# Small loads of a recurrence merged, and half of its product loads issued by ScalarE

## What was changed

The array of betas and the array of a block's own products become one in DRAM (`own`), and phi is laid out with the head first; each is then loaded for all partitions by one transfer that repeats its source, 2 transfers a chunk in place of 16. The 16 product loads of batch 1 leave SyncE: ScalarE issues 8 of them in the third step of a chunk, behind the copy `qs`, and 8 at the end of the fourth, behind the copy `kT`. Before the loop ScalarE issues those of the first two windows.

```diff
@@ build
-        "nbeta": (BATCH * H, SEQ), "kqw": ..., "tab": ...,
-        "gram": ..., "gown": (NCH, BATCH, H, NBL, BL * BL),
-        "phi": (NB, BATCH, H, D), "dec": ...,
+        "kqw": ..., "tab": ...,
+        "gram": ..., "own": (NCH, BATCH, H, OWNW),
+        "phi": (H, NB, BATCH, D), "dec": ...,
@@ normalise_and_transpose, SyncE
-                sp.dma_start(scratch["nbeta"][b * H:(b + 1) * H], beta[:, b * SEQ:(b + 1) * SEQ]).then_inc(stored, 16)
+                sp.dma_start(scratch["own"][:, b, :, NBL * BL * BL:].rearrange("c h t -> h c t"), beta[:, b * SEQ:(b + 1) * SEQ].rearrange("h (c t) -> h c t", t=C)).then_inc(stored, 16)
@@ recurrence, SyncE
             def load_small(c, slot):
-                for iq in range(QD):
-                    part = slice(iq * BH, (iq + 1) * BH)
-                    sp.dma_start(gs[part, slot]..., scratch["gown"][bass.ds(c, 1)]...).then_inc(small_in[slot], 16)
-                    sp.dma_start(bet[part, slot], scratch["nbeta"][:, bass.ds(c * C, C)]).then_inc(small_in[slot], 16)
-                for u in range(BL):
-                    sp.dma_start(phir[u * H:(u + 1) * H, slot]..., scratch["phi"][bass.ds(c * NBL, NBL)]...).then_inc(small_in[slot], 16)
+                src = scratch["own"][bass.ds(c, 1)].rearrange("c b h n -> (c b h) n")
+                sp.dma_start(own[:, slot], src.unsqueeze(0).to_broadcast([QD, BH, OWNW])).then_inc(small_in[slot], 16)
+                src = scratch["phi"][:, bass.ds(c * NBL, NBL)].rearrange("h n b i -> h (n b i)")
+                sp.dma_start(phir[:, slot].rearrange("p k b i -> p (k b i)"), src.unsqueeze(0).to_broadcast([BL, H, NBL * BATCH * D])).then_inc(small_in[slot], 16)
 
             def load_window(k, slot, b):
                 sp.dma_start(kq[:, slot, b]...).then_inc(kq_in[slot][b], 16)
-                for h in range(H):
+                for h in range(H if b == 0 else 0):
                     sp.dma_start(prod[h:P:H, slot, b, h]..., scratch["gram"][bass.ds(k, 1), b, h]...).then_inc(prod_in[slot][b], 16)
@@ recurrence, ScalarE
+            def load_products(k, slot, heads):
+
+                for h in heads:
+                    act.dma_start(prod[h:P:H, slot, 1, h]..., scratch["gram"][bass.ds(k, 1), 1, h]...).then_inc(prod_in[slot][1], 16)
+
@@ turn
                     copy_out(i, s)
+                    if s % NBL == 2 and not skip:
+                        load_products(i * 2 + s // NBL + 2, s // NBL, range(H // 2))
                     if s % 2 == 0 and not skip:
                         act.wait_ge(rows_fill, j + 1)
                         nc.scalar.activation(ET[:]..., Wb[:, 3], ACT.Copy).then_inc(rows_read, 1)
@@
                     if s % 2 == 1 and not skip:
                         keys_turned(j, b)
+                    if s % NBL == 3 and not skip:
+                        load_products(i * 2 + s // NBL + 2, s // NBL, range(H // 2, H))
@@ before the loop
             act.wait_ge(zeroed, ZEROED)
+            for slot in range(2):
+                load_products(slot, slot, range(H))
```

More of the change, by code:

```diff
@@ L21 @@
 TABW = 3 * C + 2 * NBL
+OWNW = NBL * BL * BL + C
 UNITS = 18
@@ L37, in build @@
     more = {
-        "nbeta": (BATCH * H, SEQ), "kqw": (1 + NWIN, P, BATCH, H, 2 * C), "tab": (NCH, P, BATCH, H, TABW),
-        "gram": (NWIN + 3, BATCH, H, BL, UNITS * 2 * BL), "gown": (NCH, BATCH, H, NBL, BL * BL),
-        "phi": (NB, BATCH, H, D), "dec": (BATCH, 1 + NWIN, H, D),
+        "kqw": (1 + NWIN, P, BATCH, H, 2 * C), "tab": (NCH, P, BATCH, H, TABW),
+        "gram": (NWIN + 3, BATCH, H, BL, UNITS * 2 * BL), "own": (NCH, BATCH, H, OWNW),
+        "phi": (H, NB, BATCH, D), "dec": (BATCH, 1 + NWIN, H, D),
     }
@@ L341, in grams_out @@
                                          gsb[part, 0:GK - 1, 2 * C:4 * C]).then_inc(g_stored, 16)
-                gown = scratch["gown"].rearrange("(c q) b h k (u n) -> q c b h k u n", q=4, u=BL)
+                gown = scratch["own"][:, :, :, 0:NBL * BL * BL].rearrange("(c q) b h (k u n) -> q c b h k u n", q=4, k=NBL, u=BL)
                 for q in range(4):
@@ L356, in finish @@
                 sp.wait_ge(r_read, u + 2)
-                sp.dma_start(scratch["phi"].rearrange("(f p) b h i -> p f b h i", p=P)[:, :, b, bass.ds(h, 1)].rearrange("p f h i -> p f (h i)"), rows[:, 0:2]).then_inc(r_stored, 16)
+                sp.dma_start(scratch["phi"][bass.ds(h, 1), :, b].rearrange("h (f p) i -> p (h f) i", p=P), rows[:, 0:2]).then_inc(r_stored, 16)
                 sp.dma_start(scratch["dec"][b, 1 + b:1 + b + NCH, bass.ds(h, 1)].rearrange("k h i -> k (h i)"), rows[0:NCH, 2]).then_inc(r_stored, 16)
@@ L718, in recurrence @@
     BULK = 3
-    SMALL = 16
+    SMALL = 2
+    OWN = NBL * BL * BL
     ZEROED = 13
@@ L736, in recurrence @@
         phir = sb("phir", [P, 2, NBL, BATCH, D])
-        gs = sb("gs", [P, 2, NBL, BL * BL])
-        bet = sb("bet", [P, 2, C])
+        own = sb("own", [P, 2, OWNW])
         ST = sb("ST", [P, BATCH, H, D])
@@ L781, in load_small @@
             def load_small(c, slot):
-                for iq in range(QD):
-                    part = slice(iq * BH, (iq + 1) * BH)
-                    sp.dma_start(gs[part, slot].rearrange("p k n -> p (k n)"), scratch["gown"][bass.ds(c, 1)].rearrange("c b h k n -> (c b h) (k n)")).then_inc(small_in[slot], 16)
-                    sp.dma_start(bet[part, slot], scratch["nbeta"][:, bass.ds(c * C, C)]).then_inc(small_in[slot], 16)
-                for u in range(BL):
-                    sp.dma_start(phir[u * H:(u + 1) * H, slot].rearrange("p k b i -> p (k b) i"), scratch["phi"][bass.ds(c * NBL, NBL)].rearrange("n b h i -> h (n b) i")).then_inc(small_in[slot], 16)
+                src = scratch["own"][bass.ds(c, 1)].rearrange("c b h n -> (c b h) n")
+                sp.dma_start(own[:, slot], src.unsqueeze(0).to_broadcast([QD, BH, OWNW])).then_inc(small_in[slot], 16)
+                src = scratch["phi"][:, bass.ds(c * NBL, NBL)].rearrange("h n b i -> h (n b i)")
+                sp.dma_start(phir[:, slot].rearrange("p k b i -> p (k b i)"), src.unsqueeze(0).to_broadcast([BL, H, NBL * BATCH * D])).then_inc(small_in[slot], 16)
             def load_window(k, slot, b):
                 sp.dma_start(kq[:, slot, b].rearrange("p h n -> p (h n)"), scratch["kqw"][1:][bass.ds(k, 1), :, b].rearrange("k p h n -> p (k h n)")).then_inc(kq_in[slot][b], 16)
-                for h in range(H):
+                for h in range(H if b == 0 else 0):
                     sp.dma_start(prod[h:P:H, slot, b, h].rearrange("p x n -> p (x n)"), scratch["gram"][bass.ds(k, 1), b, h].rearrange("k u n -> u (k n)")).then_inc(prod_in[slot][b], 16)
@@ L976, in keys_turned @@
                 nc.scalar.activation(kT[:, b].rearrange("p g j -> p (g j)"), Wb[:, 2], ACT.Copy, scale=1.0 / D).then_inc(keys_read, 1)
+            def load_products(k, slot, heads):
+                for h in heads:
+                    act.dma_start(prod[h:P:H, slot, 1, h].rearrange("p x n -> p (x n)"), scratch["gram"][bass.ds(k, 1), 1, h].rearrange("k u n -> u (k n)")).then_inc(prod_in[slot][1], 16)
             def turn(i, last):
@@ L1191, in solve @@
                 rL = Eb[:, 1].rearrange("p (t i) -> p t i", t=BL)
-                g = gs[:, slot, blk].rearrange("p (t u) -> p t u", t=BL)
+                g = own[:, slot, blk * BL * BL:(blk + 1) * BL * BL].rearrange("p (t u) -> p t u", t=BL)
                 def error(t):
-                    return link.put(STT(E[:, t], N[:, t], bet[:, slot, blk * BL + t:blk * BL + t + 1], rL[:, t], ALU.mult, ALU.mult))
+                    return link.put(STT(E[:, t], N[:, t], own[:, slot, OWN + blk * BL + t:OWN + blk * BL + t + 1], rL[:, t], ALU.mult, ALU.mult))
                 def carry(t, t2):
```

## The program it belongs to

```python
def step(St, inp):
    kt, qt, vt, at, bt = inp
    Sk = jnp.einsum('bhij,bhj->bhi', St, kt)
    err = Sk - vt
    Sn = at[..., None] * St - (bt[..., None] * err)[..., None] * kt[:, :, None, :]
    ot = jnp.einsum('bhij,bhj->bhi', Sn, qt)
    return (Sn, ot)
```

## The kernel as it stood

| | |
|---|---|
| time of the profiled execution | 6311.25 us |
| its span | 6309.4 us |
| granted TensorE clock, mean | 0.89 |
| PE / DVE / ACT / POOL busy, whole span | 78% / 62% / 33% / 33% |
| PE / DVE / ACT / POOL busy us, 2000 to 4850 us | 2106.07 / 1953.58 / 532.22 / 1860.36 |
| granted clock and DMA share there | 0.85, 0.44 |
| product loads issued by SyncE | 2064, of 9.0 KB |

### Profiler output for the unedited kernel

How to read it: one execution, slowest core, us unless ns; L and a number is a source line. 1 busy time by engine, 2 the same in 40 slices (tenths; PEclk the granted TensorE clock), 3 DMA queues, 4 the chain that set the end, 5 groups by cost and what they waited for, 6 DMA issues and landing times. The chain is left out here.

```text
span 6309.4 us, 106173 instructions
## 1 busy us (share of the span) xinstructions
PE 4918.1 (78%) x31348; PEld 3640.7 (58%) x31348; DVE 3937.7 (62%) x10759; ACT 2070.8 (33%) x3423; POOL 2103.2 (33%) x3081
## 2 busy tenths in 40 slices
PE   2777787777477777777777777777776999999998
PEld 1343343334266666666666666666674666666665
DVE  3688888888477766776776777677672333333333
ACT  2576776667111111111111111111112322333331
POOL 0100000000266666666666766766660000000000
PEclk9888898889688888888888888888888999999999
DMA  0477676777544444444444444444433100111100
GB/s 27 139 143 157 143 156 144 151 150 148 142 126 142 126 135 131 138 128 128 143 125 135 131 137 128 129 142 126 135 122 124 34 19 29 40 41 40 41 21 10
DMA packets 982909, 694.72 MB, mean 110 GB/s; under 512 B 763536, under 2 KB 885536, under 8 KB 973856
## 3 DMA queue, kind: packets, MB, share of 16 engines
q1 hardware_dynamic: 982592, 691.28, 41.2%
HBM read 440.93 MB, written 250.13 MB: 110 GB/s over the span
## 5 line engine op out<-in xcount | busy, mean ns | idle before, releaser
L425 PE MATMUL pj<-xnT,w 128*128 128x512 f32 x2048 | 896.1, 598 | 27.9 <-DMA hmask<-in_mask 15.5
L889 POOL TENSOR_TENSOR ST<-ST,dect 128x1024 f32<-128x1024 f32 x252 | 593.5, 2355 | 703.5 <-DMA dect<-scr_dec 703.5
L647 DVE SCALAR_TENSOR_TENSOR acc<-raw,ph,acc 128x2048 f32<-128x2048 f32 x288 | 671.7, 2351 | 108.6 <-ACT acc L527 101.6
L1027 PE MATMUL Kb<-prod,old 128*128 128x128 f32 x2552 | 404.3, 313 | 364.9 <-issue 364.9
L425 PEld LDWEIGHTS pj<-xnT,w 128*128 128x128 f32 x2048 | 392.1, 193 | 511.4 <-issue 475.7
L1198 DVE SCALAR_TENSOR_TENSOR Nb<-Eb,gs,Nb 128x32 f32<-128x32 f32 x2560 | 571.6, 248 | 63.5
L1027 PEld LDWEIGHTS Kb<-prod,old 128*128 128x128 f32 x2552 | 354.7, 218 | 386.9 <-issue 371.6
L962 ACT ACTIVATE Erow<-Tb 128x256 f32<-128x256 f32 x256 | 98.4, 384 | 1305.8 <-DVE Es L1247 1305.8
L1195 DVE SCALAR_TENSOR_TENSOR Eb<-Nb,bet,Eb 128x32 f32<-128x32 f32 x2048 | 510.9, 249 | 18.2
L936 POOL MEMSET Es<- 128x512 f32 x1 | 0.5, 525 | 1452.4 <-POOLq L253 1452.4
L1102 PE MATMUL Wb<-kq,ST 128*128 128x64 f32 x4064 | 483.5, 272 | 1.2 <-DMA kq<-scr_kqw 1.2
(11 more groups left out here) (231 smaller groups left out, 10039.1 us busy)
## 6 DMA issues: line engine op xcount, KB each, us to landing
dect<-scr_dec SPq DMA_DIRECT2D x252, 512.0 KB, 4.0
scr_tab<-tabs SPq DMA_DIRECT2D x32, 3328.0 KB, 16.1
tabt<-scr_tab SPq DMA_DIRECT2D x64, 1664.0 KB, 7.5
scr_kqw<-kqs SPq DMA_DIRECT2D x32, 2080.0 KB, 12.2
kq<-scr_kqw SPq DMA_DIRECT2D x129, 512.0 KB, 4.4
prod<-scr_gram SPq DMA_DIRECT2D x2064, 9.0 KB
phir<-scr_phi SPq DMA_DIRECT2D x512, 64.0 KB, 3.9
scr_o<-o SPq DMA_DIRECT2D x128, 256.0 KB, 2.2
```

The lines of the kernel that those rows point to most:

```text
L425: last = nc.tensor.matmul(pj[:, n], w[:, hh, k, ORDER[j]], xnT[:, k, t0:t0 + NT], start=(k == 0), stop=(k == KT - 1))
L647: ins = STT(out, raw[:, slot, k:k + SEQ], ph[:, hh, TAPS * which + k:TAPS * which + k + 1], out, ALU.mult, ALU.add)
L889: TT(part, part, dect[:, half], ALU.mult).then_inc(decayed, 1)
L1027: last = nc.tensor.matmul(hub(bank, b), old[:, s % 2, (s - lag) % NBL, b], products(b, s, lag, e), start=first, stop=False)
```

## On the chip

The edit cost 3.6% of the run time.

The kernel became slower: 6531.3 us (6529.85 to 6533.21) against 6305.3 us for the kernel before beside it, ratio 1.0357, 95% interval [1.0339, 1.0374], that is +226 us. The forecast was 6630 us, in a range of 6350 to 6850.

The account below looks back on a forecast made before the run. The prediction took the recurrence's 48.1 us chunks as stretched by SyncE's late decay load, and ScalarE's issues as delaying TensorE: −7.5 + 4.7 + 6.2 + 2.0 = +5.4 us a chunk, +335 us over 62 chunks; 6630 us, range 6350 to 6850.

Parts of the forecast that it names:

- The stretch of the kernel before: Recurrence: the late decay load, idle waits and slower clock lengthen a chunk 7 to 8 us; nearly vanishing, −7.5 us.
- The saving of 20 us a chunk on SyncE: SyncE's queue: sixteen product loads at 0.77 us and fourteen small ones at about 0.5 us leave it each chunk.
- the late decay load issued some 7 us earlier: SyncE's queue: with fewer loads there, the decay load would be issued some 7 us earlier.
- The two delays on ScalarE: ScalarE: eight product loads ahead of `ET` add 4.7 us a chunk, eight ahead of the next step's `qs` 6.2 us.
- 2.0 us for the slower clock: TensorE: clock may be low after idling on ScalarE's copies, 0 to 5 us a chunk, entered as +2.0.
- The sum: Recurrence: −7.5 + 4.7 + 6.2 + 2.0 = +5.4 us a chunk, over 62 chunks +335 us.
- The stores in smaller pieces: Outside the summed chunk terms: counted with startup as the rest, a few us.
- The strongest way to the other side: ScalarE issues a load in 0.2 us or less: −7 us a chunk, about 5900 us; chance of faster 0.19.

## Looking back

### Why the prediction was right

The main cause, shown: the change makes ScalarE issue eight loads ahead of each of two copies for which TensorE waits (`ET` in the third step of a chunk, `qs` in the first step of the next). That adds 10.8 us a chunk, where the rest of the change gives back 7.6. With the same sixteen issues put where ScalarE is idle anyway, the kernel took 5866.9 us in place of 6531.3; with only the eight of the third step put behind `ET`, 6267.3.

**The stretch of the kernel before, put at 7 to 8 us a chunk: 5.9 us in which TensorE waits behind GpSimd and its late decay load, and the slower clock after it.** Right, also in its parts. A chunk took 48.1 us; with the small loads merged and nothing else it took 40.6 (5855.5 us), 7.6 less. Of these, 5.9 us were idle time of TensorE and 1.7 busy time of the same matmuls (35.8 us of a chunk before, 34.1 with the merging alone), at a granted clock of 0.85 and 0.94. With nothing merged, but two decay loads issued ahead of the product loads, it took 40.7 (5869.0 us). With only one of the two moved it took 43.7, since the other became the late one: it is the order, not the number or size of the transfers, that counted. The forecast did not say that the lateness could jump to the next decay load.

**The saving of 20 us a chunk on SyncE, and the late decay load issued some 7 us earlier.** About right in size: in the chunks shown the sixteen product loads of batch 1 took 12.65 us, and the small loads 1.8 in place of 8.0, which makes 18.8; the decay load was issued 5.5 us earlier, counted from the store (17.2 and 22.7). But most of the saving was worth nothing. The batch 1 product loads stood behind the decay load that was late, not ahead of it. Moving them alone made the kernel slower, 6521.5 us. The merging alone would have made the change a gain of 7%.

**The two delays on ScalarE, 4.7 and 6.2 us, and 2.0 us for the slower clock, in all 12.9 us a chunk.** Right in mechanism, too large in size; this is the term that was mis-sized. The whole change's chunk, 51.4 us, less that of the merging alone, 40.6, is 10.8 us. TensorE's busy time in both kernels splits it:

```profile
core 0: us, PE busy (x) PEld busy (x) DVE busy (x) ACT busy (x) POOL busy (x), PEclk, DMA share, GB/s
2500.00:4500.00 2000.00, 1467.08 (x11543) 1323.07 (x11543) 1333.37 (x4992) 348.64 (x780) 1272.17 (x1872) 0.86 0.41 124
```

```profile
2500.00:4200.00 1700.00, 1431.27 (x12420) 1298.12 (x12420) 1413.77 (x5369) 371.97 (x839) 1363.07 (x2009) 0.94 0.52 156
```

The first row is the change, the second the merging alone. A chunk has some 296 matmuls in both. TensorE was busy for 37.7 us of the change's chunk and 34.1 of the other (1467.08/2000 of 51.37, 1431.27/1700 of 40.55), and idle for 13.7 and 6.4. So the delays cost 7.3 us in idle time, where 10.9 had been forecast, and 3.5 in slower matmuls at a granted clock of 0.86 against 0.94, where 2.0 had been put out of 0 to 5. That the total came out only 2.1 too high is in part luck: the two errors go opposite ways.

The idle time was smaller for two reasons. TensorE waited 3.7 us a chunk for `ET` (145.1/39) in place of 4.7, and 5.2 for `qs` in the step shown in place of 6.2: eight issues took 5.79 us of ScalarE where 6.2 had been put, and the first ones run while the copy ahead of them is still at work. And some of TensorE's other waits got shorter: that for GpSimd's `y` was 1.7 us a chunk (65.2/39), and 2.7 with the merging alone (114.8/42). Put one by one, clock included, the issues ahead of `ET` cost 4.3 us a chunk (6267.3 us once they stood behind it) and those ahead of `qs` 6.2.

The Trainium skill, page "DMA: Bandwidth & Descriptors", section "Issuing engines are not separate DMA queues", says that starting transfers from several engines saves only the sequencer's time to start them, "which is usually small relative to the DMA itself". No run contradicts that only issue time is saved. How long a product load takes to land the trace does not show; the small loads of the kernel before, of 4 to 64 KB, landed 3.9 to 6.1 us after their issue, beside which one issue of 0.58 us is small, as the page says. What decided here is that the issues add up (16 loads of 9.0 KB took 12.28 us of SyncE, eight took 5.79 us of ScalarE), and that the issuing engine's own copies stand behind them.

**The sum.** +5.4 us a chunk over 62 chunks, +335 us forecast; measured +3.25 us a chunk from 2500 to 4500 us and +3.4 over the whole recurrence of 64 chunks, in all 215 us, and 6 us ahead of it. The difference is mainly the 2.1 us a chunk of the oversized delays. The stores in smaller pieces were rightly counted among a few us: with the merging alone the first turn of the errors was at 1708.7 us (1707.8 before). What took the 6 us at the start was not isolated: with the move alone the first turn was at 1713.9 us, with all issues in gaps at 1706.6, but with two decay loads earlier and nothing moved also at 1714.7.

**The strongest way to the other side, an issue of 0.2 us or less on ScalarE.** It did not come: ScalarE's issue took 0.574 us, SyncE's of the same load 0.584.

**What the forecast did not see: the two halves do not add.** −451 us for the merging alone and +215 for the move alone make −236 us, but together they are +226. Once the move holds TensorE up in the third step, the late decay load costs nothing (GpSimd waited 6.0 us a chunk for it with the move alone, and TensorE not at all), so the merging has nothing left to give: with it 6531.3 us, without it 6521.5.

### What to carry to other kernels

In these runs a load moved to a compute engine's queue cost that engine its issue time at the very place where it stood in the program. Put such a load where the engine waits for somebody else (behind the copy that others need), and price each place by what the next instruction of that engine releases. On the queue that issues everything, ask which transfer is late and what stands ahead of it, before asking how to issue less; here moving two issues forward gave what merging fourteen away gave. Splitting a chunk into TensorE's busy and idle time shows how much of a stall is waiting and how much is slower matmuls behind it. And when one late load is mended, look for the next one in the queue.

### What the runs showed of the hardware

The time to issue a transfer did not go by its bytes: 0.334 us for a decay load of 512 KB, 0.58 for a product load of 9 KB (8 of the 128 partitions), 0.62 and 0.63 for the merged loads of 144 and 512 KB that repeat their source. ScalarE and SyncE needed nearly the same for the same load (0.574 and 0.584 us). In the changed kernel, after an idle time of TensorE of 3.7 us the granted clock read 0.57 from 3021 to 3025 us, and after one of 5.2 us 0.50 (1.2 GHz) from 3044 to 3048 us; in the undisturbed step between them it read 1.00 (2.4 GHz). The length of an idle time does not settle it alone: after two of 0.83 and 0.84 us the clock read 0.50 from 3012 to 3014 us, and after two of 0.83 us 1.00 from 3036 to 3037.
